# Graph network kernel: gate copy, last row sums and node fetch change places in their engines' order

### What is the reference?

```python
# layer 0: messages of the edges under the cutoff
gate = silu(edge_attr @ W1.T + b1) @ W2.T + b2 + adapt_logit
msg = gate * h[dst] * (cw * mj)[:, None]
agg = segment_sum(msg, src) / clip(segment_sum(mj, src), 1e-8)
x = layernorm(x + layernorm(x + agg) * gamma + beta)
# layer 1: degrees, then three products with the normalised adjacency
deg = segment_sum(row != col, row)
tx1 = prop(x); tx2 = 2 * prop(tx1) - x; ...
out = sum_k tx_k @ weight[k] + bias
```

### Which lines change?

In the main loop ACT copies the gate of the next round ahead of the store of the current window, and so ahead of the row sums at a turn's end; a first copy stands ahead of the loop. ACT's 25 row sums of the last quarter stand ahead of the late passes. In a round POOL issues the node row of the record before first, and then the new record and embedding row. No operation is added or removed, apart from one gate copy that has moved out of the last pass to the front.

```diff
             def turn(t):
                 for u in range(U):
+                    before, at = (u - 1) % U, (t if u > 0 else t - 1)
+                    gp.wait_ge(rec_in[before], pass_in(at, before) * 16)
+                    gp.sem_inc(pool_tick, 1)
+                    fetch_node(before)
                     gp.wait_ge(item_in[u], t * 16 + 16)
                     gp.sem_inc(pool_tick, 1)
                     gp.wait_ge(spread_made, t * U + u - U + 3 + MADE0)
                     gp.sem_inc(pool_tick, 1)
                     fetch_rec(u)
-                    before, at = (u - 1) % U, (t if u > 0 else t - 1)
-                    gp.wait_ge(rec_in[before], pass_in(at, before) * 16)
-                    gp.sem_inc(pool_tick, 1)
-                    fetch_node(before)
...
-            def keep_gate(t, u):
-
-                act.wait_ge(gate_summed, t * U + u + 1)
-                act.copy(gate[(u - 2) % U], bk(3, 0, H)).then_inc(gate_copied, 1)
+            def next_gate(t, u):
+
+                act.wait_ge(gate_summed, t * U + u + 2)
+                act.copy(gate[(u - 1) % U], bk(3, 0, H)).then_inc(gate_copied, 1)
...
                 for u in range(U):
                     w = EARLY + t * U + u
-                    keep_gate(t, u)
                     turn_rec(t, u)
                     if ahead or u < U - 1:
                         lo_hots(w + 1, u + 1)
+                    next_gate(t, u)
                     store(w, COUNT_BANK[u % 2], before if ahead or u < U - 1 else after)
                 degrees(c, j)
 
+            act.wait_ge(gate_summed, 1)
+            act.copy(gate[U - 2], bk(3, 0, H)).then_inc(gate_copied, 1)
             lo_hots(EARLY, 0)
...
-            with act.Fori(0, n_more) as k:
-                for u in range(U):
-                    keep_gate(PT + k, u)
-                    turn_rec(PT + k, u)
-            keep_gate(n_more + PT, 0)
-            turn_rec(n_more + PT, 0)
-            keep_gate(n_more + PT, 1)
             for b in range(NB):
                 act.wait_ge(deg_made, (QC - 1) * ST * TOTS + 1 + b)
                 act.activation(deg_junk[:, :CHUNK], counts[:, b, (QC - 1) * CHUNK:QC * CHUNK], ACT.Copy, accum_out=deg_parts[:, QC - 1, b:b + 1]).then_inc(deg_made, 1)
+            with act.Fori(0, n_more) as k:
+                for u in range(U):
+                    turn_rec(PT + k, u)
+                    next_gate(PT + k, u)
+            turn_rec(n_more + PT, 0)
+            next_gate(n_more + PT, 0)
```

### What did one profiled run look like?

The page is one execution under the profiler, slowest core; times in us unless marked ns, Lnnn a source line. Parts: engine busy times, 40 slices in busy tenths (PEclk is TensorE's granted clock), DMA queues, the critical chain, the costliest instruction groups (busy, mean ns, idle before and its releaser), DMA issues.

```text
span 1470.5 us, 33037 instructions
## 1 busy us (share of the span) xinstructions
PE 1085.5 (74%) x5842; PEld 715.4 (49%) x5843; DVE 1055.9 (72%) x2681; ACT 743.2 (51%) x2149; POOL 643.5 (44%) x598
## 2 busy tenths in 40 slices
PE   2897788868777877787778777877778714078895
PEld 2786565634444444444444444444444402078895
DVE  5675888877778777777777777877878782955422
ACT  1443344466666666666676666666676607000001
POOL 5600100056666666666666666666766621000000
PEclk9999999989998998999899899999999957589995
DMA  4555544410100000101010101010111200000000
GB/s 99 149 187 196 168 150 144 140 35 15 17 16 16 16 17 16 27 16 17 15 17 15 17 15 29 16 17 15 17 17 16 18 16 6 16 2 1 0 1 17
DMA packets 78530, 63.46 MB, mean 43 GB/s; under 512 B 47460, under 2 KB 67908, under 8 KB 78378
## 3 DMA queue, kind: packets, MB, share of 16 engines
q1 hardware_dynamic: 56158, 42.62, 10.1%
q0 software_dynamic: 17968, 18.58, 6.9%
q10 hardware_dynamic: 4380, 1.99, 0.6%
HBM read 37.75 MB, written 25.39 MB: 43 GB/s over the span
## 4 chain that ended last, share of the span: by engine, by line
PE 36%; DVE 20%; issue 17%; ACT 11%; ACTq 6%; DVEq 6%; DMA 2%; SPq 1%; POOL 0%; POOLq 0%
PE psum L881 17%; PE psum L907 8%; DVE low L1105 8%; ACT low L710 5%; PE psum L819 5%; ACTq L391 3%; DVE low L1066 3%; PE psum L835 2%; DVE low L1132 2%; DVE low L1103 2%; ACT low L763 2%; DVEq L1066 1%; ACT low L724 1%; DVEq L391 1%; ACTq L710 1%
## 5 line engine op out<-in xcount | busy, mean ns | idle before, releaser
L881 PE MATMUL psum<-low 128*128 128x384 f32 (+1 forms) x1044 | 461.5, 584 | 142.1 <-DVE low L1105 141.8
L569 POOL DMA_INDIRECT low<-hidden_table,low x172 | 214.5, 1247 | 365.1 <-issue 193.0
L1066 DVE TENSOR_SCALAR low<-iota_w,low,win_off 128x350 f16<-128x350 f16 x1120 | 341.4, 372 | 27.3 <-issue 24.3
L881 PEld LDWEIGHTS psum<-low 128*128 128x128 f32 x1044 | 210.9, 216 | 292.1 <-issue 252.5
L710 ACT ACTIVATE low<-iota_w,low 128x128 f16<-128x128 f16 x840 | 263.7, 389 | 120.3 <-issue 120.3
L1105 DVE SCALAR_TENSOR_TENSOR low<-iota_w,low 128x1200 f32<-128x1200 f16 x174 | 255.7, 1470 | 6.3 <-DVE low L1103 0.2
L835 PE MATMUL psum<-low 128*128 128x350 f16 x1120 | 216.7, 325 | 39.0 <-DVE low L1069 31.7
L573 POOL DMA_INDIRECT low<-node_table,low x174 | 208.0, 1195 | 54.8 <-issue 52.1
L570 POOL DMA_INDIRECT low<-emb_table,low x174 | 173.0, 994 | 53.0 <-issue 52.7
L907 PE MATMUL psum<-low,big 128*128 128x144 bf16 x1875 | 123.1, 231 | 71.8 <-DVEq L1211 63.6
L835 PEld LDWEIGHTS psum<-low 128*128 128x128 f16 x1120 | 104.4, 101 | 120.7 <-DVE low L1069 43.7
(11 more groups left out here) (204 smaller groups left out, 941.8 us busy)
## 6 DMA issues: line engine op xcount, KB each, us to landing
hidden_table<-big SPq DMA_DIRECT2D x75, 255.0 KB, 2.5
big<-in_edge_attr_dram SPq DMA_DIRECT2D x75, 195.3 KB, 2.9
low<-emb_table,low POOLq DMA_INDIRECT x174, 2.3
low<-node_table,low POOLq DMA_INDIRECT x174, 3.2
low<-near_lists SPq DMA_DIRECT2D x172, 2.0 KB, 1.6
low<-hidden_table,low POOLq DMA_INDIRECT x172, 2.9
big<-in_edge_attr_dram SPq DMA_DIRECT2D x25, 78.1 KB
hidden_table<-big SPq DMA_DIRECT2D x25, 76.5 KB
```

Of the source, the lines that this page charges most:

```text
L569: gp.indirect_dma_start(rec[u], None, table, bass.IndirectOffsetOnAxis(ap=item[u][:, 0:1].bitcast(I32), axis=0)).then_inc(rec_in[u], 16)
L881: mm = pe.matmul(bk(bank, 0, (hi - lo) * H), hot_m[r], spread[r][:, lo:hi, :].rearrange("p b h -> p (b h)"), start=False, stop=False, skip ...
L1066: hot = v.tensor_scalar(hot_w[u % 2][e], iota_w[:, :WC], code[:, bass.ds(t + e, 1)], cols_of(win_off, w, 1), ALU.subtract, ALU.is_equal)
```

### What were the times without the change?

| what | value |
|---|---|
| median of three runs | 1471.13 us (1469.26 to 1471.25) |
| the profiled execution: its time, its span | 1472.32 us, 1470.5 us |
| busy in the span: PE, DVE, ACT, POOL | 1085.5, 1055.9, 743.2, 643.5 us |
| main loop, 275 to 1180 us | 168 rounds, 905 us |
| POOL issue in the main loop, mean: record, embedding row, node row | 1246, 987, 1194 ns |
| DVE's spread of a message (L1105), mean | 1470 ns |
| ACT's store of a window (L666), mean in the main loop | 445 ns |
| granted TensorE clock 300 to 600 us, 1190 to 1260 us | 0.90, 0.65 |

### What happened to the run time?

Change in run time: -2.9%.

The changed kernel took 1429.33 us (1425.8 to 1430.62, four runs) against 1471.19 us for the kernel before on the same chip: a ratio of 0.971 (0.9686 to 0.9735), 41.9 us less. The profiled execution took 1430.62 us, its span is 1428.9 us.

A forecast was written before the change was run, and what follows sets the result against it. The prediction took a latency loop over two rounds, with no engine full, to set the main loop's pace. Savings of 15 + 18.5 + 2 = 35.5 us gave 1436 us, with a range from 1412 to 1456.

The forecast's parts named there:

- The loop is a chain of latencies, and the store was a link of it: Main loop: a latency loop over two rounds sets the pace; the store delays ACT's gate copy by 0.35 us.
- The loop's term: Main loop: taking the store from ahead of the gate copy saves 15 us, at most 64 x 0.35 = 22 us.
- the discount of a third: Main loop: 15 us counted of 22, because TensorE is sometimes late and another wait ends last in some rounds.
- Nothing for the row sums at a turn's end: Turn's end: degree sums leave the gate's path, but DVE is busy with its totals, so nothing is counted.
- The end of the passes: Behind the last adds: DVE's wait for ACT's 25 row sums goes, as they fit ACT's idle time; 18.5 us.
- POOL: 2 us in the passes: Late passes: POOL fetches one node row during DVE's totals instead of after them, which may save 2 us.
- The way to a slower kernel: Main loop: POOL's landing waits make its rounds 5.7 us, losing 50 us, so 1501 us; slower by over 0.2%: chance 0.05.

### Why was the prediction right, and which term was too small?

The change made the kernel 41.9 us faster (1471.19 to 1429.33 us; 35.5 us were forecast). The main cause is ACT's order in the main loop: the gate's copy no longer stands behind the store of a window, and the loop went from 884.62 to 860.22 us, 24.4 us less. The second is that ACT's 25 row sums fill time in which ACT was idle, and DVE no longer waits for them behind the last add: 18.63 us before, 0.38 us after.

*The loop is a chain of latencies, and the store was a link of it.* Right. The forecast said that a chain over two rounds sets the pace, from ACT's gate copy over DVE's message and spread and TensorE's add back to ACT, and that the store sits in it. With the gate copy moved alone, in the kernel before, the loop went from 884.62 to 859.7 us. With everything changed but the copy put back behind the store, it was 877.36 us and the kernel took 1451.41 us. The rounds are not alike, though: of the 132.6 us that DVE waited for the gate before, 119.1 us lie in the third rounds of the turns, in 41 of the 42, and none in the second.

*The loop's term: 15 us, of at most 64 x 0.35 = 22 us.* Too small, and this is the term that was mis-sized: the loop lost 24.4 us. Cut once more, at the first and the last of the loop's 168 messages, the two traces put 21.7 us of this between them (302.89 to 1175.15 us before, 303.16 to 1153.68 us after), just inside the ceiling, and 2.7 us ahead of the first message, a gain that the sum did not have. In the kernel before the first gate copy stood behind ACT's one-hots of a window, and DVE waited 2.71 us for it. In the changed kernel the first copy (L749) stands ahead of them and DVE does not wait. Timelines, before and then after:

```profile
302.68 0.18 ACT L729 COPY low<-psum 128x48 f32<-128x48 f32 x1
302.89 0.27 DVE L1103 SCALAR_TENSOR_TENSOR low<-low 128x48 f32<-128x48 f32 x1 [2.71 <-ACT low L729]
```

```profile
302.19 0.20 ACT L749 COPY low<-psum 128x48 f32<-128x48 f32 x1 [0.40 <-PE psum L859]
303.16 0.27 DVE L1104 SCALAR_TENSOR_TENSOR low<-low 128x48 f32<-128x48 f32 x1
```

Between the messages it is the discount of a third that was wrong. Its first reason was that TensorE is late in some rounds, so that the gate's sums come about only when the store ends. The traced loop before has no such round: by the timelines of TensorE and ACT the sums had ended at least 1.56 us before the copy began in each of the 167 rounds behind the first (median 2.78 us), so it was always ACT's own order that the copy waited for. In the round whose copy began at 715.04 us the sums had ended at 712.67 + 0.42 = 713.09 us, and DVE waited 3.52 us:

```profile
712.67 0.42 PE L873 MATMUL psum<-w2x,low 49*128 49x48 f32 x2
...
715.26 0.27 DVE L1103 SCALAR_TENSOR_TENSOR low<-low 128x48 f32<-128x48 f32 x1 [3.52 <-ACT low L729]
```

All in all DVE's waits for the gate fell by 28.9 us, from 132.6 over 64 waits to 103.7 over 45: by 18.9 us in the third rounds of the turns, to nothing from 8.6 us in the first rounds (the first message's 2.7 us among them), and by 1.4 us in the other two. How the rounds shift against one another was not taken apart further, and the loop with the late row sums alone put back, the same instructions, took 866.08 us, 5.9 us more than the changed kernel's, so that 21.7 us came so near to 64 x 0.35 may be chance.

*Nothing for the row sums at a turn's end.* The forecast's reason was that DVE is busy with its totals then. That holds in most turns: in 13 of the 42 DVE waited for a copy that stood right behind the row sums, 5.9 us in all, and after the change in none. What this is worth to the kernel is not settled. With the copy behind them again at each turn's end, and ahead of the store in the other rounds, the ratio to the kernel before was 0.9742 against 0.971, with overlapping intervals, and the loop, 864.24 against 860.22 us, differs by less than the 5.9 us between kernels with the same loop.

*The end of the passes: 18.5 us.* Right. DVE's wait behind the last add went from 18.63 to 0.38 us. The sums ran beside DVE's own 25 totals, which took 25.32 us against 25.39, so they cost nothing there. With the sums alone put behind the passes again the wait was 19.58 us.

*POOL: 2 us in the passes.* Right in kind, and half the size, 1.1 us: the passes took 23.13 us before and 21.99 after; in all kernels with the new order 21.6 to 22.2 us, with the old order 23.1 to 23.6 us.

*The way to a slower kernel: POOL waits for the landing and becomes the slowest engine.* The wait is there and the price is not shown. In 106 rounds of the loop POOL waited for the record, 100.4 us in all and never over 1.2 us, and a round of POOL in the trace took 4.66 us where 4.9 had been worked out; the loop's rounds take 860.22 / 168 = 5.1 us. POOL's order alone, in the kernel before, gave a ratio of 0.9986 (0.9972 to 0.9999). In the chain of work that ended last in the changed kernel the record's landing has 9% of the span, yet with POOL's old order and ACT's new one the loop took 856.0 us, only 4.2 us less, which is within the 5.9 us above. The Trainium skill ("Perfetto Trace Analysis", section "DMA Instruction — SWDGE (GPSIMD)") says that for a DMA issued by POOL the profiled time ends when its descriptors are made, not when the data has moved. The trace agrees: in the round read, the record's issue shows 0.94 us, while its landing takes 2.9 us from the issue (median).

Busy shares would have pointed elsewhere. In the loop before, TensorE was busy for 693.27 and DVE for 689.01 of 884.62 us, ACT for only 587.92, and the gain came from the order of ACT's work, with its busy time hardly changed (591.16 us after). The windows of the two loops, before and then after (length, then busy us of PE, PE's weight loads, DVE, ACT and POOL, granted clock, DMA share, GB/s):

```profile
298.04:1182.66 884.62, 693.27 (x2529) 372.60 (x2526) 689.01 (x1891) 587.92 (x1684) 575.81 (x504) 0.91 0.12 18
```

```profile
301.03:1161.25 860.22, 690.92 (x2526) 369.39 (x2523) 688.37 (x1890) 591.16 (x1688) 600.54 (x504) 0.92 0.12 19
```

The Trainium skill ("Perfetto Trace Analysis", section "Identifying the Most-Contended Engine") advises to optimize the engine with the highest occupancy first. These rows alone do not lead to the gain that way: no engine is full, and the engine whose order held the link is busy for less time than two others. What led to it were DVE's waits, 132.6 us for ACT's copy.

### What carries over to other kernels?

Where no engine is full, follow one item round the loop and look, on every engine that it passes, at what stands ahead of it in that engine's order; an instruction whose result is needed only later belongs behind one that another engine is already waiting for, even if it is only 0.45 us long. Look at the loop's first and last rounds apart from the rest: here 2.7 of the 24.4 us lay ahead of the first message. Work with a late deadline goes into an idle stretch that the same engine already has: look for the longest idle time before an instruction and for the last releaser at a join. Before a kernel that is a few microseconds faster is explained, cut both spans at the same events, since a part of the difference may lie in a stretch that the change does not touch.

### What did the runs show of the hardware that was not expected?

The projection at the kernel's end, 150 small matmuls, can run at either level of TensorE's clock. In the changed kernel, as in the kernel before and in the five other kernels run here, it ran mostly at the level of 1.2 GHz; with only POOL's fetch order put back it ran at 2.4 GHz throughout. Just ahead of it TensorE did the same in both: 625 matmuls of the filter at a granted clock of 0.96, then a pause of 1.34 us. In the changed kernel the clock fell some 2 us after the projection's first matmul; in the other it did not fall before the projection's end. Windows of the changed kernel and then of the other, filter and projection:

```profile
1342.00:1385.00 43.00, 40.51 (x625) 40.33 (x625) 12.76 (x38) 0.00 (x0) 0.00 (x0) 0.96 0.00 1
1385.00:1414.00 29.00, 28.15 (x150) 27.55 (x150) 3.08 (x5) 9.10 (x25) 0.00 (x0) 0.54 0.00 1
```

```profile
1342.00:1384.00 42.00, 40.87 (x625) 40.69 (x625) 11.50 (x36) 0.00 (x0) 0.00 (x0) 0.96 0.00 1
1384.00:1402.00 18.00, 17.22 (x150) 15.48 (x150) 2.95 (x4) 9.10 (x25) 0.00 (x0) 1.00 0.00 1
```

TensorE's time for the projection was 17.22 us there against 28.15 us, and the whole stretch behind the passes took 210.43 us against 219.96 us: the clock level weighed more than the 4.2 us between the two loops. Why it was granted is open. It is hardly one lucky execution: the four runs of that kernel lie within 2.5 us (1418.59 to 1421.05 us), and their mean granted clock was 0.907 to 0.911, against 0.900 to 0.903 in the four of the changed kernel; but only one execution of each was read instruction by instruction. The Trainium skill ("TensorE: Matmul & The Clock Gate", section "What's actually happening") gives the gate two states, 1.2 and 2.4 GHz, set by how busy the engine has lately been. The rows agree on the two levels; no run here shows what tipped it.
